# One layer of two attentions and two feed-forwards: the first attention's front runs one turn ahead, and its stacks are filled by transfers

## What was changed

- The front of attention A (`A_norm`, `A_xT`, the projections, `A_max`, `A_m`) is done one turn ahead, so three sequences and the rest of a fourth are in flight; there is one turn more (35 for 34), and the first and last ones are partial.
- Queries and keys come out of TensorE already with channels on partitions (`A_qk`). ScalarE writes the first bf16 part, VectorE the other two; twelve transfers copy the parts to the rows of the stacks, six begun by ScalarE and six by SyncE. `A_split` and `A_turn` are gone. The rows of maxima in `qTa` are written by a transfer, 2 rows for 32.
- Sums of the exponentials have a step of their own (`B_sm1`, `B_sm3`). ScalarE evicts the values scaled by the gate, VectorE takes the reciprocal, and GpSimd multiplies and adds. GpSimd also applies the norms and weighs branch two.
- Five weights are turned on the host; the constants are loaded in two parts, and part of the memsets comes after the first turn.
- The list of steps has a new order.

```diff
-_DVE = "A_qkv A_m A_out F0_h F0_out B_gate B_q B_w B_pos B_ks B_vs B_out F1_h F1_out " \
-    "A_o B_pv1 B_pv2 B_pv3"
+_DVE = "A_v A_m A_out F0_h F0_out B_gate B_q B_w B_pos B_ks B_vs B_out F1_h F1_out " \
+    "A_o B_sm1 B_pv2 B_sm3"
...
+AHEAD_BY_ONE = ("A_norm", "A_x", "A_xT", "A_qk", "A_v", "A_max", "A_m")
...
+        STACKED = [((0, 1, 2), (0, 3, 5)), ((3, 4), (1, 4)), ((5,), (2,))]
...
+                def stack(_):
+                    for third, (q_parts, k_parts) in list(enumerate(STACKED))[1:]:
+                        sp.wait_ge(*at(i, "split", third + 1))
+                        for stacks, of, parts in ((qTa, 0, q_parts), (kTa, 1, k_parts)):
+                            for part in parts:
+                                sp.dma_start(stacks[DA * part:DA * (part + 1), :, :], thirds[:, third, of, :])\
+                                    .then_inc(s["stacked"], 16)
...
-                def a_turn(n):
-                    tb, is_k, half = n // 4, n // 2 % 2, n % 2
-                    b = fill("A_turn", n)[0:2 * KA, :].bitcast(BF16)
-                    pe.wait_ge(*at(i, "k_split" if is_k else "q_split", tb + 1))
-                    carry_waits()
-                    stack = kstack if is_k else qstack
-                    for j in range(H // 2):
-                        wide = 2 if j < H // 2 - 1 else 1
-                        mm = pe.transpose(b[0:wide * KA, j * P:(j + 1) * P],
...
+                def a_qk(_):
+                    b = fill("A_qk", needs=emptied("A_xT"))
+                    for of in range(2):
+                        mm = pe.matmul(b[:, of * T:(of + 1) * T], wqkv[:, of * C:(of + 1) * C], xnT_a[:, :], start=True, stop=True)
+                    filled(mm)
...
+                def a_qk(_):                                             # ScalarE
+                    act.wait_ge(*at(i, *was_filled("A_qk")))
+                    b = bank_of("A_qk")
+                    for of in range(2):
+                        ins = act.activation(thirds[:, 0, of, :], b[:, of * T:(of + 1) * T], ACT.Identity, bias=bqk[:, of:of + 1])
+                    ins.then_inc(s["split"], 1)
+                    for of in range(2):
+                        ins = act.activation(qk[:, of, :], b[:, of * T:(of + 1) * T], ACT.Identity, bias=bqk[:, of:of + 1])
+                    ins.then_inc(s["act_used"], 1)
+                    act.wait_ge(*at(i, "split", 1))
+                    for stacks, of, parts in ((qTa, 0, STACKED[0][0]), (kTa, 1, STACKED[0][1])):
+                        for part in parts:
+                            act.dma_start(stacks[DA * part:DA * (part + 1), :, :], thirds[:, 0, of, :]).then_inc(s["stacked"], 16)
+
+                def values_scaled(name, g, branch):
...
+                    act.activation(unscaled[:, n % 2, :], bank_of(name, g)[:, 0:T], ACT.Copy, scale=gate[:, branch:branch + 1])\
+                        .then_inc(s["act_used"], 1)
...
-                def normalise(name, g, branch):
-                    rd = rb[:, walk.among((name, g), ("B_pv1", "B_pv3")) % 2, :]
+                def invert(name, g):
+                    n = walk.among((name, g), SUMS)
+                    dve.wait_ge(*at(i, "summed", max(0, n - 1)))
                     b = full_bank(name, g)
-                    then(dve.reciprocal(rd, b[:, T:2 * T]))
...
+                    empties(dve.reciprocal(rb[:, n % 2, :], b[:, 0:T]))
...
+                def normalise(name, n, x, dst):                          # GpSimd
+                    rsqrt(name, n)
+                    pool.wait_ge(*at(i, "rstd", done("rstd", name)))
+                    for tb in range(TB):
+                        ins = pool.tensor_scalar(dst[:, tb, :], x[:, tb, :], mv[:, tb, 0:1], rstd[:, tb:tb + 1],
+                                                 ALU.subtract, ALU.mult)
+                    ins.then_inc(s["xn"], 1)
...
+                def third_branch(g):                                     # GpSimd
...
+                    then(pool.tensor_tensor(unscaled[:, n % 2, :], unscaled[:, n % 2, :], rb[:, n % 2, :], ALU.mult))
...
+                    pool.tensor_tensor(osum[:, g, :], unscaled[:, n % 2, :], osum[:, g, :], ALU.add).then_inc(s["summed"], 1)
```

The order, from its head to the spread keys' first use, and around the new projections:

```diff
-    B_krope A_norm B_qn:0 B_out B_q:0 F1_norm B_krT A_xT B_v:0 B_vw:0 A_qkv:0 B_q:1 B_kn:0 A_split:0 A_qkv:1
-    B_max1:0 A_split:1 F1_xT A_turn:0 B_max1:1 F1_h:0 A_turn:1 B_v:1 B_max1:2 B_rank F1_h:1 A_turn:2 A_turn:3
...
+    B_vw:0 B_v:0 B_krope B_qn:0 A_norm B_q:0 B_krT B_out B_kn:0 F1_norm B_q:1 B_v:1 B_rank A_t:0 B_w:0 F1_xT
+    A_t:1 B_qn:1 B_vw:1 F1_h:0 B_max1:0 A_t:2 A_t:3 B_kn:1 B_max1:1 A_t:4 B_pos B_q:2 F1_h:1 B_max1:2 B_wn:0
...
+    F0_h:2 B_t1:11 B_m3 B_s2:0 F0_out B_n2:0 B_norm A_qk B_pv1:3 A_v B_t3:0 B_t3:1 B_t3:2 B_s2:1 B_t3:3 B_sm1:3
+    B_t3:4 B_n2:1 B_pv3:0 B_t3:5 B_sm3:0 B_t3:6 A_max:0 A_max:1 B_pv3:1 A_max:2 B_sm3:1 B_t3:7 A_max:3 A_max:4
```

More of the change, by code:

```diff
@@ L72 @@
[L72 to L76, removed]
@@ L120 @@
 NEWEST = ("B_norm", "B_xT", "B_small", "B_imp", "B_rms", "B_nT")
+AHEAD_BY_ONE = ("A_norm", "A_x", "A_xT", "A_qk", "A_v", "A_max", "A_m")
+ONLY_AHEAD = [step for step in ORDER if step[0] in AHEAD_BY_ONE]
+NO_AHEAD = [step for step in ORDER if step not in ONLY_AHEAD]
 ONLY_NEWEST = [step for step in ORDER if step[0] in NEWEST or step[0][:2] in ("A_", "F0")]
@@ L319, in build @@
         vsel = sb("vsel", [P, NG, G, VD])
[L322 to L325, removed]
+        staged = probs[:, 0, 1, 0:2 * P]
+        w_int = [probs[:, n, 0, 0:HID].bitcast(I32) for n in range(3)]
         p2T = sb("p2T", [P, NG, T])
@@ L474, in _ @@
             load(0)
+            for dst, src in FIRST:
+                sp.dma_start(dst, src).then_inc(s["first_loaded"], 16)
+            for dst, src in REST[0::2]:
+                sp.dma_start(dst, src).then_inc(s["rest_loaded"], 16)
             for i in walk.first():
                 turn(i, stores=False)
-            for i in range(2, NSEQ):
+            for i in range(3, NSEQ):
                 turn(i, more=i + 1 < NSEQ)
@@ L485, in _ @@
         def _(pe):
[L486 to L496, removed]
+            pe.wait_ge(s["first_loaded"], 16 * len(FIRST))
+            pe.wait_ge(s["set_dve"], 1)
             pe.wait_ge(s["set_pool"], 1)
@@ L573, in pv @@
                     pr = probs[:, slot_of_probs(use["t"], g), :, :]
[L574 to L582, removed]
+                    for tb in range(TB):
+                        for j in range(G):
+                            weights = pr[:, 0, j * P:(j + 1) * P] if tb else \
+                                pr[:, 1 + j // 2, (j % 2) * T:(j % 2 + 1) * T]
+                            stationary = ones[:, 0:VD] if sums else use["v"][:, tb, G * g + j, :]
+                            mm = pe.matmul(b[VD * j:VD * (j + 1), tb * P:T], stationary, weights,
+                                           start=(tb == 0), stop=(tb == 1), skip_group_check=True)
                     filled(mm)
                 def a_pv(u):
+                    if u == 0:
+                        pe.wait_ge(*at(i, *emptied_before("A_v")))
                     b = fill("A_pv", u)
@@ L637, in ffn_out, with a_v @@
                     filled(mm)
-                def a_qkv(tb):
-                    b = fill("A_qkv", tb, needs=emptied("A_xT"))
-                    filled(pe.matmul(b[:, 0:3 * C], xnT[:, tb * P:(tb + 1) * P], wqkv[:, :], start=True, stop=True))
-                def a_turn(n):
-                    tb, is_k, half = n // 4, n // 2 % 2, n % 2
-                    b = fill("A_turn", n)[0:2 * KA, :].bitcast(BF16)
-                    pe.wait_ge(*at(i, "k_split" if is_k else "q_split", tb + 1))
-                    carry_waits()
-                    stack = kstack if is_k else qstack
-                    for j in range(H // 2):
-                        wide = 2 if j < H // 2 - 1 else 1
-                        mm = pe.transpose(b[0:wide * KA, j * P:(j + 1) * P],
-                                          stack[:, tb, half * 8 + j:half * 8 + j + wide, :, :]
-                                          .rearrange("p w s d -> p (w s d)"), ident_h[:, :])
+                def a_qk(_):
[3 more added lines that the diff above has]
+                    filled(mm)
+                def a_v(_):
+                    b = fill("A_v", needs=emptied("A_xT"))
+                    for tb in range(TB):
+                        mm = pe.matmul(b[:, tb * C:(tb + 1) * C], xnT_a[:, tb * P:(tb + 1) * P], wqkv[:, 2 * C:3 * C],
+                                       start=True, stop=True)
                     filled(mm)
@@ L880, in _ @@
             for i in walk.first():
+                if i == 1:
+                    pe.wait_ge(s["rest_loaded"], 16 * len(REST))
+                    pe.wait_ge(s["set_dve"], 3)
                 turn(i)
-            for i in range(2, NSEQ):
+            for i in range(3, NSEQ):
                 turn(i)
@@ L889, in _ @@
         def _(act):
-            for n, (name, integer, dst, k) in enumerate(TURNED):
```

(91 more changed lines are left out.)

249 lines of the change are left out of this document (105 added, 144 removed).

## The computation

```python
# attention A, 16 heads of 8 channels, causal
qkv = einsum('btc,dc->btd', layernorm(x), W_attn) + b_attn
att = softmax(where(causal, q @ k.T / sqrt(8), -inf)); y = (att @ v) @ W_proj.T + b_proj
# attention B, 16 heads of 96 (32 + 64 rotated), values of 32
nq = rms(x @ w_cq) * g;  ckv = rms(x @ w_ckv) * g
a1 = attn(q, k from ckv and x @ w_krope, v from ckv, causal)
a2 = attn(q, keys and values of the 32 tokens that rank highest by x @ w_imp)
a3 = attn(q, x @ w_wink, x @ w_winv, causal)
out = (g[0]*a1 + g[1]*a2 + g[2]*a3) @ w_proj      # g = softmax(mean(x @ w_gate))
# feed-forward, integer weights scaled by 1/127
h = silu(x @ w_gate.T) * (x @ w_up.T);  y = h @ w_down.T
```

## Where the time went without the edit

| | |
|---|---|
| median of three runs (lowest, highest) | 3847.59 us (3842.85, 3852.12) |
| profiled execution, its span | 3848.26 us, 3846.4 us |
| TensorE busy | 3537.6 us, 92% |
| VectorE busy | 2926.3 us, 76% |
| ScalarE busy | 1846.6 us, 48% |
| GpSimd busy | 639.0 us, 17% |
| TensorE's granted clock, mean | 0.982 |
| DMA queue of the kernel, share of 16 engines | 11.7% |
| one memset of 32 rows of k1T on VectorE, at the start | 3.47 us |
| one exp of a bank of scores on ScalarE, mean | 597 ns |
| transfer of one half group of queries, issue to landing, median | 3.0 us |

### Profiler output for the unedited kernel

The page is one execution under the profiler, slowest core; times in us unless marked ns, Lnnn a source line. Parts: engine busy times, 40 slices in busy tenths (PEclk is TensorE's granted clock), DMA queues, the critical chain, the costliest instruction groups (busy, mean ns, idle before and its releaser), DMA issues.

```text
span 3846.4 us, 77111 instructions
## 1 busy us (share of the span) xinstructions
PE 3537.6 (92%) x31031; PEld 2575.3 (67%) x31351; DVE 2926.3 (76%) x6320; ACT 1846.6 (48%) x3244; POOL 639.0 (17%) x1032
## 2 busy tenths in 40 slices
PE   2799999999999999999999999999999999999998
PEld 1477666677666677666677666677666677666666
DVE  3577778777777777778777778777778777778776
ACT  1344555444555444545444555444555444555443
POOL 0111111111111111121111111111121111121110
PEclk9899999999999999999999999999999999999999
DMA  2110111110111110111110111110111110111110
GB/s 58 27 28 21 37 37 34 29 29 21 37 37 33 30 29 21 37 37 30 33 29 21 37 37 31 33 29 21 37 37 29 34 29 21 37 37 30 33 28 20
DMA packets 137887, 120.53 MB, mean 31 GB/s; under 512 B 18209, under 2 KB 136737, under 8 KB 137537
## 3 DMA queue, kind: packets, MB, share of 16 engines
q1 hardware_dynamic: 137536, 115.61, 11.7%
HBM read 9.65 MB, written 4.19 MB: 4 GB/s over the span
## 4 chain that ended last, share of the span: by engine, by line
PE 77%; DVE 9%; DMA 4%; ACT 4%; issue 2%; POOL 2%; SPq 1%; DVEq 0%; POOLq 0%; ACTq 0%
PE sk L563 20%; PE by_dve L580 9%; PE sq L547 8%; PE sq L550 5%; PE by_dve L615 5%; PE sk L566 4%; DMA k1T<-shift_b 3%; PE by_act L652 3%; PE by_dve L628 3%; PE by_act L597 2%; PE by_dve L629 2%; ACT kTa L905 2%; PE by_dve L635 2%; PE by_act L622 2%; PE by_act L782 2%
## 5 line engine op out<-in xcount | busy, mean ns | idle before, releaser
L925 ACT ACTIVATE probs<-sk 128x512 f32<-128x512 f32 x1152 | 684.7, 597 | 826.4 <-PE sk L566 683.3
L1118 DVE RECIPROCAL rb<-by_dve 128x256 f32<-128x256 f32 x256 | 449.1, 1754 | 199.2 <-PE by_dve L580 199.2
L1089 DVE TENSOR_REDUCE negs_b<-sq 128x2 f32<-128x512 f32 (+1 forms) x768 | 514.3, 686 | 58.2 <-PE sq L550 53.3
L1398 POOL TENSOR_TENSOR full<-full 128x512 f32<-128x512 f32 x256 | 325.2, 1271 | 873.0 <-DVE full L1176 873.0
L1369 POOL TENSOR_TENSOR rstd<-var,minus_half 128x2 f32<-128x2 f32 (+1 forms) x161 | 122.9, 763 | 1839.4 <-DVE var L1077 1565.9
L563 PE MATMUL sk<-qT,kwT 128*128 128x128 f32 (+1 forms) x2048 | 397.1, 331 | 3.0 <-DMA qT<-shift_b 2.8
L563 PE MATMUL sk<-qT,k1T 128*128 128x128 f32 (+1 forms) x2048 | 398.3, 329 | 0.4 <-DMA qT<-shift_b 0.4
L550 PE MATMUL sq<-mask_q,ident_h 128*128 128x256 bf16 (+1 forms) x1152 | 365.5, 317 | 0.0
L566 PE MATMUL sk<-mask_k,ident_h 128*128 128x256 bf16 (+1 forms) x1152 | 356.6, 310 | 0.0
L563 PEld LDWEIGHTS sk<-qT,kwT 128*128 128x128 f32 x2048 | 307.8, 191 | 53.5 <-issue 12.7
L1089 DVE TENSOR_REDUCE negs_a<-sq 128x2 f32<-128x512 f32 (+1 forms) x384 | 252.3, 687 | 100.3 <-PE sq L550 95.9
(11 more groups left out here) (226 smaller groups left out, 6834.4 us busy)
## 6 DMA issues: line engine op xcount, KB each, us to landing
qT<-full SPq DMA_DIRECT2D x256, 128.0 KB, 3.0
k1T<-shift_b SPq DMA_DIRECT2D x128, 256.0 KB, 4.7
kwT<-full SPq DMA_DIRECT2D x256, 128.0 KB, 3.0
x<-L_attn_a_x SPq DMA_DIRECT2D x32, 128.0 KB, 2.1
out<-y SPq DMA_DIRECT2D x32, 128.0 KB, 1.8
qT<-shift_b SPq DMA_DIRECT2D x64, 16.0 KB, 2.1
wwink<-c_w_wink SPq DMA_DIRECT2D x1, 768.0 KB, 5.0
wlora<-c_w_dq SPq DMA_DIRECT2D x1, 576.0 KB, 5.2
```

The lines of the kernel that those rows point to most:

```text
L925: act.activation(probs[:, slot_of_probs(use["t"], g), t, :], sk[n % 2][:, :], ACT.Exp, scale=use["scale"]).then_inc(s["probs"], 1)
L1089: dve.tensor_reduce(dst[:, int(m % PIECES > 0), first + hs[0]:first + hs[-1] + 1], sq[n % 2][:, :].rearrange("p (j w) -> p j w", w=w), AX_ ...
L1118: then(dve.reciprocal(rd, b[:, T:2 * T]))
L1398: pool.tensor_tensor(products[:, :, 0, :], products[:, :, 0, :], products[:, :, 1, :], ALU.add)\
```

## Timing with the edit

Faster: a run takes 4.7% less time than it did.

The kernel after takes 3665.65 us (median of four runs, 3654.19 to 3673.57) against 3845.41 us before: a ratio of 0.9528, 95% interval 0.9497 to 0.9559, or 180 us less. The forecast was 3482 us, range 3400 to 3600: the right side, but half of the gain did not come. The profiled execution took 3670.14 us, with a mean granted clock of TensorE of 0.974 (0.982 before).

What follows compares the result with a forecast made beforehand. The prediction took TensorE to bound the kernel, busy 3537.6 of 3846.4 us. It summed 3847 - 200 (work) - 125 (waits) - 30 (clock) - 35 (start) + 25 (added) = 3482 us, range 3400 to 3600.

Steps and rivals of the forecast that it cites:

- late exponentials, GpSimd beside VectorE and one more partial turn: Costs added by the change across the whole kernel, counted together as 25 us more.
- some 15 us of other TensorE work stand in between, against about 11 us for casts, issues and landing: Before the first attention's maxima, which need twelve transfers landed: 15 us of other TensorE work against about 11 us.
- Removed work: Stack transposes leave TensorE, 6.3 us a turn over 32 sequences: 200 us less; its projections and scores stay.
- Removed waits: TensorE's waits for spread keys (67.8 us), stack evictions (35.5) and about half of osum's 42.8 go: 125 us less.
- Clock: TensorE's clock, 0.982 on average, sinks after the waits to be removed; 30 us less given to it.
- Start: Before TensorE's first projection, host-turned weights and memsets put off take about 35 us of 60 us of waits.
- The strongest way to slower: Casts, issues, landing and GpSimd's products before the output projection exposed every turn: 14 us of new waits, 3930 us.

## Afterwards

### Why the forecast had the side right and the size wrong

**What the gain of 180 us is made of.** The change swaps one way of filling the stacks of queries and keys for another, and it reorders the rest of the kernel. The swap by itself brings nothing. TensorE no longer turns the stacks: with as many transposes put back into the changed kernel it took 3842 us, as much as the kernel before (3849 beside it), against 3666 us without, so this work is worth 177 us there. The twelve transfers that fill the stacks in its place cost 187 us: without them the changed kernel took 3479 us. The two waits that the transfers bring were about the same with the transposes put back (76.4 and 58.4 us for 76.2 and 51.7), so the two prices can be set side by side; no run has the transposes without the transfers, and this is an estimate from two runs. What is left by difference, 180 - 177 + 187 = 190 us, is by this estimate the main cause of the gain: the rest of the change, that is the new order with the first attention's front one turn ahead, and the work moved to GpSimd. It took away TensorE's waits for the spread keys (67.8 us, now 1.7) and for the sums over branches (42.8 us, now 3.6) and 30 us at the end of the kernel. Which of its parts does how much was not separated.

The removed transposes also need the new order to be worth anything. Cut from the kernel before alone, they made that kernel 28 us slower (3876 us): TensorE only came sooner to maxima that VectorE had not reduced (88 us of waits), and its clock fell from 1.00 to 0.90 in about half of the turns. The changed kernel has other TensorE work in that stretch, VectorE is busy 78 us a turn for 90, and such a wait is not there.

**The main cause of the miss.** The forecast gave 25 us in all to late exponentials, GpSimd beside VectorE and one more partial turn, and took the transfers as hidden: "some 15 us of other TensorE work stand in between, against about 11 us for casts, issues and landing". That is the step that failed, on both sides of the comparison. Without a stop, TensorE had only 11.9 us of other work between the start of ScalarE's casts and the maxima; and where TensorE waited for the data in the changed kernel, they had landed 15.7 to 18.0 us after that start. Without the twelve transfers the changed kernel took 3479 us, so they cost 187 us, in three parts:

- ScalarE begins six of them, 0.62 us each at the median, and makes no exponentials meanwhile. TensorE has two banks of scores and stops for 2.5 us in every turn; the clock of the stretch behind falls too. With transfers of one row for eight, having SyncE begin all twelve took the time from 3606 to 3490 us: 116.5 us. With transfers at full size the same move did not help: it made the kernel 59 us slower (3724 us), since TensorE then came sooner to data that had not landed (134.0 us of waits for 51.7).
- The data land late. With one row for eight the time fell from 3666 to 3606 us: 59 us, 10 of them at the start, the rest as waits and as low clock behind them, above all in four turns of 116.0 to 118.9 us with a wait for the landing of 1.4 to 3.2 us each. Other turns had such waits of up to 2.2 us and took no more than 112.6 us.
- Twelve small ones against none: 11 us, nearly all at the start.

In the forecast's figure for late exponentials the wait alone (76.2 us) was three times the whole term, since the begin was not priced on the engine that also computes.

**Removed work, 200 us forecast.** The transposes that TensorE no longer does were to save 6.3 us a turn. Right in mechanism in the new order. TensorE's busy time at full clock fell from 107.75 to 103.38 us a turn, 4.4 for the 6.3 forecast; put back, the transposes cost 177 us. That removing them would count by itself was taken for granted, and did not hold in the old order, where it made the kernel 28 us slower.

**Removed waits, 125 us forecast.** Right, and a little more: the three named waits, for the spread keys, for the evictions of the turned stacks and for the sums over branches, sank from 146.1 to 5.3 us, 141 us. But TensorE's idle time in all fell by only 50 us (308.8 to 258.6), as new waits took their place.

**Clock, 30 us forecast.** Wrong in sign. The mean granted clock went from 0.982 to 0.974, because the waits that went were followed by new ones. Without transfers it was 0.995 and the same matmuls were busy 74.7 us less. The Trainium skill, "TensorE: Matmul & The Clock Gate", section "HAM oscillation — how this bites in real kernels", tells that waits for DMA send the array back to half clock, again and again. The traces of this case agree, and show the same behind waits for another engine: in the changed kernel the granted clock read 0.50 for 20 us behind a wait of 3.21 us for the landing, and for 3.3 us behind a wait of 2.5 us for ScalarE's exponentials.

```profile
2542.50:2562.50 20.00, 20.00 (x113) 9.14 (x113) 9.03 (x11) 2.52 (x5) 2.12 (x3) 0.50 0.03 8
1426.20:1429.50 3.30, 3.30 (x16) 2.86 (x14) 1.38 (x2) 0.71 (x2) 0.00 (x0) 0.50 0.64 61
```

The stacks held zeros in the run without transfers. Zeros alone do not keep the clock high: the old kernel with zeros in its stacks had 0.942. That they did nothing to the clock of the changed kernel is not shown.

**Start, 35 us forecast.** Weights turned on the host and memsets put off were to bring it. Missed at the start; a like amount came at the end, from another source, which is luck. TensorE still waits 17.1 us before its first transpose, 28.6 for the first two fillings of the stacks and 28.2 for the memsets put off, and the first output projection comes at 147.35 us (148.92 before). The shorter partial turns at the end gave 30 us.

**The strongest way to slower** (casts, issues and landing exposed in every turn, with GpSimd's products before the output projection) was half real: the first, with the exponentials that ScalarE's begins held up, is what cost the 187 us, 5.8 us a turn for the 14 assumed (110.64 - 104.83) and 20 at the start (194 us between the two profiled executions, 187 between the medians). GpSimd's products cost nothing there: the wait before the output projection is 3.6 us, once. With all twelve begun by SyncE at full size it came nearest, 3724 us.

### What to carry to other kernels

A transfer begun by an engine that computes is work on that engine: price it at the length of its row on the queue (0.62 us here), times how many follow each other, against the buffers that the next engine has filled (two here). The Trainium skill, "DMA: Bandwidth & Descriptors", section "Rules for kernel authors", says that spreading transfers over engines does not help their bandwidth and saves only time to issue them. The traces agree: with SyncE beginning all twelve at full size the last one was begun 1.4 us later than with ScalarE beginning six, and the data landed no later. But the begins that save this time are on ScalarE, and there they cost TensorE a stop of 2.5 us a turn.

Before you take a transfer as hidden, measure its cover in a run without it. Here the cover was 11.9 us and not the 15 that were counted, and removing one stop of TensorE (the 2.5 us for exponentials) shortened it and laid the next one bare.

In this case work taken from the bounding engine was a gain only where no other engine was nearly as busy in the same stretch: in the old order VectorE was busy for 4.72 of the 5 us around the cut. So read the busy time by stretch, not by kernel. And a wait of 2 to 3 us can cost far more than its length in clock, or nothing more: sort the turns by their granted clock before you price one.

### What the runs showed of the hardware that was not expected

- The kernel before with its transposes of the stacks cut had 5.3 us less work for TensorE a turn and was slower by 0.7%, through the clock alone: turns of 111.04 us at 1.00 and of 120.41 us at 0.90, with the same instructions. Two neighbouring turns with the same waits within 0.2 us took 119.84 us at 0.91 and 111.05 at 1.00.
- Twelve transfers of 64 KB between rows of the on-chip memory, each to 8 partitions, are slow. In the 7.56 us behind their last begin the DMA engines moved 53 GB/s and were half busy (0.51); in a turn in which TensorE waited for them, 42 GB/s and 0.52 over 10.70 us. The 128 KB transfers of queries to 32 partitions land in 3.0 us, one-row transfers in 1.9 us (medians). Whether the few target partitions or the transfers' number in flight make them slow was not tried.
